# A graph network's two layers: each node's last edge, when it comes from the node itself, is taken from the node's own row instead of being gathered

## The diff under test

For each node VectorE compares the last entry of its list (place deg - 1, if that is below 64) with the node's own number; `fself` is 1 where they are the same, and the edge count used from there on is one less for these nodes. In layer 0 the mean adds `fself` times the node's own h. In layer 1 the message of that edge is computed for a whole tile, one tile ahead: ScalarE copies h, TensorE transposes it, multiplies it with both halves of We1 and with We2, ScalarE applies relu and sigmoid and scales h by the gate and by `fself`. TensorE then adds it to the sum ahead of the first chunk, and VectorE's copy that starts the running maximum becomes a maximum with it. The row kept for each node grows from 256 to 260 words to hold `fself`.

```diff
-    OWN = H + 2 * D
+
+    B_AT = 4
+    X_AT = B_AT + H
+    H_AT = X_AT + D
+    OWN = H_AT + D
...
+        own_h = hot_b[:, 0:2 * D].bitcast(F32)
+        own_m = hot_b[:, 2 * D:4 * D].bitcast(F32)
+        own_hT = hot_b[0:D + 1, 4 * D:4 * D + 2 * P].bitcast(F32)
+        own_act = hot_b[0:H, 4 * D + 2 * P:4 * D + 4 * P].bitcast(F32)
...
+            st.link(v.tensor_scalar(last_at[:, :], deg[:, :], -1.0, None, ALU.add))
+            st.link(v.tensor_scalar(last_node[:, :], last_at[:, :], 0.0, float(RUN - 1), ALU.max, ALU.min))
+            st.link(v.tensor_tensor(last_node[:, :], last_node[:, :], last_at[:, :], ALU.is_equal))
+            st.link(v.scalar_tensor_tensor(out=last_node[:, :], in0=q_node[:, 0:T], scalar=1.0, in1=last_node[:, :],
+                                           op0=ALU.add, op1=ALU.mult))
+            st.link(v.tensor_scalar(last_node[:, :], last_node[:, :], -1.0, None, ALU.add))
...
-            def sort_tiles(tiles_at, next_at, h, count, tails, stored=None):
-                st.link(v.tensor_tensor(valid[:, :, :], bc_mid(iota_run[:, :], THALF), bc(deg[:, tiles_at], RUN),
+            def sort_tiles(tiles_at, tile_at, next_at, h, count, tails, stored=None):
+
+                wait_alone(v, s_land[h], count)
+                for k in range(THALF):
+                    one = tile_at(k)
+                    st.done(v.scalar_tensor_tensor(out=valid[:, k, :], in0=iota_run[:, :], scalar=last_at[:, one],
+                                                   in1=runs[:, h, k, :], op0=ALU.is_equal, op1=ALU.mult,
+                                                   accum_out=last_src[:, k:k + 1]))
+                st.wait_alone()
+                st.link_alone(v.tensor_tensor(fself[:, tiles_at], last_src[:, :], last_node[:, tiles_at], ALU.is_equal))
+                st.link_alone(v.tensor_tensor(deg[:, tiles_at], deg[:, tiles_at], fself[:, tiles_at], ALU.subtract))
+                st.link_alone(v.tensor_tensor(valid[:, :, :], bc_mid(iota_run[:, :], THALF), bc(deg[:, tiles_at], RUN),
                                         ALU.is_lt))
-                wait_alone(v, s_land[h], count)
...
-            SORT = 1 + 1 + 7 * (WINDOW // 8) + 7 * (WINDOW // 8 - 1) + 10
+            SORT = THALF + 2 + 1 + 1 + 7 * (WINDOW // 8) + 7 * (WINDOW // 8 - 1) + 10
...
+                wait_alone(v, s_xh[c], q * 48 + 48)
+                st.link(v.scalar_tensor_tensor(out=sum3[:, :], in0=xh[:, c, D:2 * D],
+                                               scalar=fself[:, bass.ds(q * 2 + c, 1)], in1=sum3[:, :],
+                                               op0=ALU.mult, op1=ALU.add))
...
+                v.tensor_copy(node[:, c, 0:1], fself[:, bass.ds(q * 2 + c, 1)]).then_inc(s_h1, 1)
...
-                v.tensor_copy(run_max[:, :], chunk_max[:, :]).then_inc(s_acc, 1)
+                wait_alone(v, s_om, i + 1)
+                v.tensor_tensor(run_max[:, :], chunk_max[:, :], own_m[:, :], ALU.max).then_inc(s_acc, 1)
...
+            def own_copy(i):
+
+                if not isinstance(i, int) or i:
+                    act.wait_ge(s_om, i)
+                act.activation(own_h[:, :], own[:, bass.ds(i & 3, 1), H_AT:H_AT + D].rearrange("p a b -> p (a b)"),
+                               ACT.Copy).then_inc(s_own_copies, 1)
+
+            def own_transposed(i):
+                act.wait_ge(s_own_products, i * 3 + 1)
+                act.activation(own_hT[0:D, :], ps_h[0:D, P:2 * P], ACT.Copy).then_inc(s_own_copies, 1)
+
+            def own_hidden(i):
+                act.wait_ge(s_own_products, i * 3 + 2)
+                act.activation(own_act[:, :], ps_h[:, 2 * P:3 * P], ACT.Relu).then_inc(s_own_copies, 1)
+
+            def own_message(i):
+
+                act.wait_ge(s_own_products, i * 3 + 3)
+                act.activation(own_gate[:, 0:1], ps_h[:, 3 * P:3 * P + 1], ACT.Sigmoid, bias=be2_col[:, 0:1]
+                               ).then_inc(s_ogate, 1)
+                act.wait_ge(s_ogate, i * 2 + 1)
+                act.activation(own_gate[:, 1:2], own[:, bass.ds(i & 3, 1), 0:1].rearrange("p a b -> p (a b)"), ACT.Copy,
+                               scale=own_gate[:, 0:1]).then_inc(s_ogate, 1)
+                act.wait_ge(s_ogate, i * 2 + 2)
+                act.activation(own_m[:, :], own_h[:, :], ACT.Copy, scale=own_gate[:, 1:2]).then_inc(s_om, 1)
...
+                if next_it is not None:
+                    wait_alone(act, s_own, i * 16 + 32)
+                    own_copy(i + 1)
...
                 gate_of(before + 1)
+                if next_it is not None:
+                    own_transposed(i + 1)
...
                     copy_b(i + 1)
+                    own_hidden(i + 1)
...
+                    own_message(i + 1)
                     gate_of(before + n)
...
+            def own_transpose(i):
+                wait_alone(pe, s_own_copies, i * 3 + 1)
+                pe.transpose(ps_h[0:D, P:2 * P], own_h[:, :], ident[:, :]).then_inc(s_own_products, 1)
+
+            def own_products(i):
+                wait_alone(pe, s_own_copies, i * 3 + 2)
+                pe.matmul(ps_h[:, 2 * P:3 * P], w_ab[:, 0:H], own_hT[:, :], start=True, stop=False)
+                pe.matmul(ps_h[:, 2 * P:3 * P], w_ab[:, H:2 * H], own_hT[:, :], start=False, stop=True).then_inc(s_own_products, 1)
+
+            def own_score(i):
+                wait_alone(pe, s_own_copies, i * 3 + 3)
+                pe.matmul(ps_h[:, 3 * P:3 * P + 1], own_act[:, :], we2_col[:, :], start=True, stop=True).then_inc(s_own_products, 1)
+
+            def chunk_sum(w, first=None):
+
                 wait_alone(pe, s_msg, w + 1)
+                if first is not None:
+                    wait_alone(pe, s_om, first + 1)
+                    pe.matmul(ps_sum[:, 0:D], ident[:, :], own_m[:, :], start=True, stop=False, skip_group_check=True)
                 for k in range(SLOTS):
-                    last = pe.matmul(ps_sum[:, 0:D], ident[:, :], msg[:, k, :], start=first and k == 0, stop=False,
+                    last = pe.matmul(ps_sum[:, 0:D], ident[:, :], msg[:, k, :], start=False, stop=False,
                                      skip_group_check=True)
                 last.then_inc(s_msgf, 1)
...
+            def tile(i, before_it, next_it):
 
                 slots, slots_before, n, before = walk.tile()
+                if next_it is not None:
+                    own_transpose(next_it)
                 if before_it is not None:
                     sum_transposes(before_it, before)
-                chunk_sum(before, first=True)
+                chunk_sum(before, first=i)
                 if before_it is not None:
                     hidden(before_it)
                 for e in range(1, ECHUNKS):
                     chunk_sum(before + e)
                 if before_it is not None:
                     output(before_it)
+                if next_it is not None:
+                    own_products(next_it)
+                    own_score(next_it)
```

More of the change, by code:

```diff
@@ L202, in gnn_kernel @@
         rdeg = sb("rdeg", [P, T])
+        fself = sb("fself", [P, T])
+        last_src = sb("last_src", [P, THALF])
+        own_gate = sb("own_gate", [P, 2])
+        we2_col = sb("we2_col", [H, 1])
         ctl = sb("ctl", [1, T, 10], I32)
@@ L314, in gnn_kernel @@
         normed = sb("normed", [P, D])
-        node = sb("node", [P, 2, H + 2 * D + H])
+        node = sb("node", [P, 2, OWN + H])
         node_id = sb("node_id", [P, 2, 1], I32)
@@ L323, in gnn_kernel @@
         xacc = sb("xacc", [P, D])
+        last_at, last_node = h2T[:, 0:T], catT[:, 0:T]
+        own_h = hot_b[:, 0:2 * D].bitcast(F32)
+        own_m = hot_b[:, 2 * D:4 * D].bitcast(F32)
+        own_hT = hot_b[0:D + 1, 4 * D:4 * D + 2 * P].bitcast(F32)
+        own_act = hot_b[0:H, 4 * D + 2 * P:4 * D + 4 * P].bitcast(F32)
         own_f = own[:, :, :].rearrange("p a w -> p (a w)")
@@ L467, in gnn_kernel @@
         s_msgf = sem("s_msgf")
+        s_hotfree = sem("s_hotfree")
+        s_own_copies = sem("s_own_copies")
+        s_own_products = sem("s_own_products")
+        s_ogate = sem("s_ogate")
+        s_om = sem("s_om")
         s_hid = sem("s_hid")
@@ L545, in gnn_kernel @@
         X_DMAS = 16 * 2
-        W_DMAS = 16 * 14
+        W_DMAS = 16 * 15
         H0_DMAS = 16 * (1 + 2 * TITER)
@@ L897, in _ @@
             st.done(v.memset(hT[D:D + 1, :], 1.0))
+            st.done(v.memset(node[:, :, 0:B_AT], 0.0))
             st.done(v.memset(srt[:, :, :, RUN:SROW], 0))
@@ L1057, in stage_sorted @@
                 wait_alone(v, s_srt, count)
-            SORT = 1 + 1 + 7 * (WINDOW // 8) + 7 * (WINDOW // 8 - 1) + 10
+            SORT = THALF + 2 + 1 + 1 + 7 * (WINDOW // 8) + 7 * (WINDOW // 8 - 1) + 10
             for h in range(2):
-                sort_tiles(slice(h * THALF, (h + 1) * THALF), slice((2 + h) * THALF, (3 + h) * THALF), h, 16 * THALF,
-                           2 * h + 1)
+                sort_tiles(slice(h * THALF, (h + 1) * THALF), lambda k: slice(h * THALF + k, h * THALF + k + 1),
```

(73 more changed lines are left out.)

## What the kernel has to compute

```python
h = max(layernorm(x), 0)                       # layer 0
mean = segment_sum(h[src], dst) / max(deg, 1)
x = x + relu(h @ W_self + mean @ W_neigh + b)

h = max(layernorm(x), 0)                       # layer 1
xs = h[src]
hid = relu(concat([xs, h[dst]], 1) @ We1 + be1)
m = sigmoid(hid @ We2 + be2) * xs
m_sum, m_max = segment_sum(m, dst), segment_max(m, dst)
x = x + h + relu(concat([m_max, m_sum, h], 1) @ Wn1 + bn1) @ Wn2 + bn2
```

## Where the time went without the edit

| | before |
|---|---|
| median of 3 runs | 5728.38 us |
| the profiled execution | 5726.75 us, span 5725.0 us |
| busy PE / DVE / ACT / POOL | 65% / 74% / 33% / 72% |
| granted TensorE clock, 600 to 2300 us | 0.97 |
| granted TensorE clock, from 2500 us on | 0.50 |
| sort (from some 200 to 450 us) | DVE busy 248 of the 300 us from 300 to 600 |
| early gathers | 971.1 to 2423.8 us, 780 instructions |
| gathers of layer 1 | 2441.9 to 5574.7 us, 2,496 instructions |
| 2440 to 3200 us | 607 POOL instructions, DVE busy 543 us |
| 4800 to 5400 us | 481 POOL instructions, DVE busy 492 us, PE 432 us |
| 5400 to 5575 us | 130 POOL instructions, DVE busy 141 us |

### Its profile

The page is one execution under the profiler, slowest core; times in us unless marked ns, Lnnn a source line. Parts: engine busy times, 40 slices in busy tenths (PEclk is TensorE's granted clock), DMA queues, the critical chain, the costliest instruction groups (busy, mean ns, idle before and its releaser), DMA issues.

```text
span 5725.0 us, 110353 instructions
## 1 busy us (share of the span) xinstructions
PE 3697.4 (65%) x25175; PEld 3357.8 (59%) x25176; DVE 4245.4 (74%) x9019; ACT 1897.6 (33%) x4035; POOL 4137.6 (72%) x3884
## 2 busy tenths in 40 slices
PE   0001888988888888645565666666666767777771
PEld 0001788888888887545555555556555666666660
DVE  5788778877777777467777777777787778888881
ACT  6101777877777777401111111111111111111110
POOL 5243656788888888777777777777777777777766
PEclk9999999999999999855555555555555555555555
DMA  7210112333333333443333333333333334334440
GB/s 235 75 36 14 25 39 63 123 124 122 123 125 124 124 121 124 137 106 111 107 105 113 113 111 113 111 113 111 119 113 117 119 113 124 118 119 126 124 113 22
DMA packets 402218, 611.87 MB, mean 107 GB/s; under 512 B 191933, under 2 KB 274979, under 8 KB 402107
## 3 DMA queue, kind: packets, MB, share of 16 engines
q0 software_dynamic: 182688, 377.75, 23.0%
q1 hardware_dynamic: 150357, 130.12, 7.1%
q10 hardware_dynamic: 69094, 103.21, 5.7%
HBM read 470.99 MB, written 118.43 MB: 103 GB/s over the span
## 4 chain that ended last, share of the span: by engine, by line
POOL 42%; issue 20%; PE 14%; DVE 12%; DMA 4%; DVEq 2%; ACTq 2%; ACT 2%; POOLq 1%; SPq 0%; PEld 0%
POOL counts_f L572 20%; POOL extra_f L572 16%; PE ps_acc L1785 5%; POOL records L594 2%; PE ps_acc L1884 2%; DMA counts_f<-hA_table,stage 2%; DVE msg L1443 2%; DVE act_w L1432 2%; PE ps_acc L1815 1%; POOL own_rows L618 1%; PE ps L1807 1%; DVE chunk_max L1448 1%; DMA counts_f<-counts_f 1%; POOL out_dram L717 1%; DVE pre L1037 1%
## 5 line engine op out<-in xcount | busy, mean ns | idle before, releaser
L572 POOL DMA_INDIRECT counts_f<-hA_table,stage x2496 | 2360.2, 946 | 784.3 <-issue 747.6
L1785 PE MATMUL ps_acc<-msg,ident 128*128 128x64 f32 (+1 forms) x4974 | 1229.6, 427 | 1007.0 <-DVE msg L1443 1007.0
L1785 PEld LDWEIGHTS ps_acc<-msg,ident 128*128 128x128 f32 x4974 | 1115.2, 328 | 1112.8 <-DVE msg L1443 1111.1
L1601 ACT ACTIVATE counts_f<-ps 128x784 bf16<-128x784 f32 x1568 | 1267.9, 823 | 435.3 <-PE ps L1807 367.7
L572 POOL DMA_INDIRECT extra_f<-hA_table,estage x780 | 1083.2, 1389 | 237.7 <-issue 233.4
L1815 PE MATMUL ps_acc<-pieces_f,counts_f 128*128 128x192 bf16 x9604 | 1037.6, 249 | 3.0 <-issue 3.0
L1807 PE MATMUL ps<-hot 128*128 128x196 bf16 x6272 | 826.8, 256 | 237.4 <-ACT counts_f L1601 151.0
L1693 ACT ACTIVATE ps<-z,be_col 128x4 f32<-128x4 f32 x854 | 228.1, 267 | 2208.1 <-DVE z L1438 1941.6
L1426 DVE TENSOR_TENSOR pre<-counts_f,ps 128x512 f32 (+1 forms) x854 | 585.7, 686 | 473.7 <-SPq L864 302.2
L1815 PEld LDWEIGHTS ps_acc<-pieces_f,counts_f 128*128 128x128 bf16 x9604 | 899.4, 139 | 4.9 <-issue 3.6
L1807 PEld LDWEIGHTS ps<-hot 128*128 128x128 bf16 x6272 | 542.8, 99 | 326.0 <-issue 299.7
(11 more groups left out here) (244 smaller groups left out, 3228.1 us busy)
## 6 DMA issues: line engine op xcount, KB each, us to landing
early_rows<-extra_f SPq DMA_DIRECT2D x196, 384.0 KB, 2.3
counts_f<-early_rows ACTq DMA_DIRECT2D x98, 768.0 KB
counts_f<-hA_table,stage POOLq DMA_INDIRECT x2496
counts_f<-counts_f SPq DMA_DIRECT2D x78, 288.0 KB, 2.6
own<-own_rows ACTq DMA_DIRECT2D x98, 128.0 KB
extra_f<-hA_table,estage POOLq DMA_INDIRECT x780
hA_table<-node ACTq DMA_DIRECT2D x98, 96.0 KB
sorted_rows<-srt SPq DMA_DIRECT2D x14, 252.0 KB, 2.6
```

Source lines behind the costliest of these rows:

```text
L572: return pool.indirect_dma_start(to, None, table, bass.IndirectOffsetOnAxis(ap=idx, axis=axis))
L1601: act.activation(counts[:, c, nodes, :].rearrange("p (b h) t -> p b (h t)", h=2), ps_pairs[g & 1][:, :].rearrange("p (b w) -> p b w", b=BA ...
L1785: return pe.matmul(ps_sum[:, 0:D], ident[:, :], rows, start=False, stop=False, skip_group_check=True)
```

## Expected

GpSimd's gathers were taken to set layer 1's pace, with little room left in VectorE's chain. Layer 1's -40 us and layer 0's +45 us sum to near zero: 5735 us predicted, range 5660 to 5800.

## Measured

Run time went down by 0.67%.

The kernel takes 5687.92 us (median of 8 runs, 5683.89 to 5692.91) against 5727.29 us before (8 runs). The ratio is 0.9933, with a 95% interval from 0.9922 to 0.9944: faster by 0.67%, where 0.13% slower was forecast. The profiled execution took 5688.71 us, its span is 5686.5 us.

The account below looks back on a forecast made before the run.

Parts of the forecast that it names:

- VectorE's small operations in layer 0: Layer 0's mean and new h: two small operations per tile, partly covered by GpSimd's slower gathers, cost 10 to 15 us.
- The sort: Layer 0's sort on VectorE: seven small operations and two more for each of 14 halves, costing about 33 us.
- Layer 1: Layer 1 overall: early tiles gain 65 us, the middle comes out even, the last 28 lose 15 to 45; about -40 us.
- 96 gathers fewer: Layer 1's GpSimd gathers: 75 groups of 32 instead of 78, at 1.26 us a gather, about 120 us saved.
- TensorE's added products: Layer 1, ahead of the third chunk's sum: five more products per tile, 2.5 to 3.5 us more chain against 0.7 saved.

Follow-up runs that it names:

- run 139: Not a label: "In that run 139 operations" counts operations in the kernel before with only the mean's operation added, multiplying by zeros; 5673.09 us, ratio 0.9904.

## Afterwards

### Why the prediction was wrong: a longer pause of VectorE shortened GpSimd's gathers

The kernel went from 5727.29 to 5687.92 us, 39 us or 0.67% faster. The forecast was 5735 us, with 5660 to 5800 as its range and a chance of 0.40 for faster: the time lies in the range, the direction was missed.

**The main cause.** The operation that the change adds to layer 0's mean gives the kernel 55 us that have nothing to do with what it computes. Put alone into the kernel before, multiplying by zeros, it brought the time to 5673.09 us (-55); taken out of the changed kernel, it brought the time to 5744.0 us (+56). With everything else of the change but this operation the kernel was 0.26% slower than before. Layer 0 counts edges with large bf16 comparisons on VectorE (one-hot operations, in pairs), and beside them GpSimd gathers 780 times 128 rows for layer 1. These early gathers set the pace of the stage, and their duration depends on VectorE: 0.95 us for one that begins ahead of a one-hot operation, 1.94 us for one that begins 0.10 us into it. The added operation widens the pause between two one-hot pairs from 1.01 to 1.41 us in the rounds compared, enough for one more gather per tile to begin in time: 122 of the 780 took 1.7 us or more, 213 before. The average of the gathers fell from 1,389 to 1,317 ns, their stage from 1452.7 to 1397.9 us. The same operation at another place of the tile's step gave nothing back: the kernel took 5739.2 us, 11 us more than before, and the stage 1460.0 us.

**The step that failed.** The prediction counted VectorE's small operations in layer 0 as a cost of 10 to 15 us, covered for the most part by GpSimd's gathers of 1,415 ns. It took that duration as a given. The rows held a hint: the same instruction takes 946 ns in layer 1 and 1,389 ns here, 0.44 us more, and the traces show that this excess falls on the gathers that begin while a one-hot operation runs. Whoever moves VectorE's operations moves it too. The term came out at -46 us (the stage -54.8, and 8.8 lost ahead of it) instead of +10 to +15.

**The sort: right, a little small.** Nine more operations in each of 14 halves were put at 33 us (126 of them at the 285 ns named make 36); with the sort's additions alone the kernel was 39.5 us slower, and no later stage gave it back.

**Layer 1: right in its mechanism, nearly right in size.** The forecast was 96 gathers fewer, worth 120 us if nothing opposed, and about -40 us after TensorE's added products. The count was exact (2,400 instead of 2,496 gathers) and the stage became 31.1 us shorter. The mechanism is the one named: VectorE works through a tile's edges in chunks and has one message buffer, and TensorE puts the next tile's products ahead of its sum of the third chunk's messages, which frees that buffer. In a late tile of the kernel after (timeline, TensorE and VectorE: start, duration, engine, line; in brackets the idle time before and its releaser):

```profile
5014.48 0.64 PE L2012 MATMUL ps_y<-own,ident 128*128 x2
...
5014.91 0.74 PE L1973 MATMUL ps<-hot,w_ab 65*128 65x128 f32 x2
...
5015.44 0.64 PE L1974 MATMUL ps<-hot,w_ab 65*128 65x128 f32 x2
...
5016.54 0.56 PE L1978 MATMUL ps<-we_col,hot 128*128 128x1 f32 x2 [0.46 <-ACT hot L1753]
...
5018.10 2.79 PE L1871 MATMUL ps_acc<-msg,ident 128*128 x8 [1.00 <-issue]
...
5020.82 0.69 PE L2037 MATMUL ps_acc<-zeros 1*128 1x64 f32 x2
...
5021.89 0.42 DVE L1490 TENSOR_TENSOR msg<-counts_f,ps 128x256 f32<-128x256 f32 x1 [4.67 <-PE ps_acc L2037]
```

The products (L1973, L1974) and the score (L1978), with ScalarE's relu between them, come ahead of the sum (L1871, L2037); the message at 5021.89 has waited 4.67 us for it. But not all of this wait is new. The kernel before waits at the same place, for ScalarE's gate, though TensorE's sum (L1785) follows the node update (L1909) at once:

```profile
5025.82 0.63 PE L1909 MATMUL ps_y<-own,ident 128*128 x2
...
5026.25 0.64 PE L1785 MATMUL ps_acc<-msg,ident 128*128 x2
...
5030.11 0.27 ACT L1693 ACTIVATE ps<-z,be_col 128x4 f32<-128x4 f32 x1 [2.66 <-issue]
...
5030.68 0.42 DVE L1443 TENSOR_TENSOR msg<-counts_f,ps 128x256 f32<-128x256 f32 x1 [2.12 <-ACT ps L1693]
```

At this message, the fourth of a tile, VectorE waited 192.9 us for ScalarE and 1.4 us for TensorE in all before, and 345.5 us for TensorE after. All waits ahead of messages grew from 278.3 to 469.8 us, 2.0 us a tile, where 2.5 to 3.5 us were estimated. Where VectorE used to wait for rows anyway it costs nothing: the wait for landed rows fell from 302.2 to 139.6 us, and from 3500 to 4500 us GpSimd ran 801 gathers in both kernels. In the late tiles it does cost: from 4800 to 5400 us it ran 432 where it ran 481 before; from 4800 to 5500 us it waited 94 us for TensorE to free ring places, 15 us before. With the computation of the message left out, TensorE's products and ScalarE's steps both, 71 us came back (5616.86 us), and the gathers' stage fell to 3029.5 us. That run also shows that the gathers saved are worth 103 us (3132.8 - 3029.5), not 120: they cost 1.25 us each with their issue, as before, but GpSimd's waits for anything else than its own issue grew from 37 to 52 us. TensorE's granted clock is 0.50 in layer 1 in both kernels, its 1.2 GHz level, so the added products are paid at that level.

**The sum.** By the runs the sort's +39.5 us and the mean's operation's -55, and by the trace layer 1's -31, give -47; measured are -39. In the trace the rest lies in layer 0: without the mean's operation the changed kernel's early stage takes 1459.9 us against 1452.5 with the sort's additions alone, 7 us more. The copy of the node's flag and the wider row are what is left to cause that; neither was run alone, so this share stays argued. It is small: the same stage took 1397.9 us in the changed kernel and 1393.7 us in the one that differs from it in layer 1 alone.

**What stays open.** Why the stage is shorter with the operation alone in the old kernel (1386.1 us) than inside the change (1397.9 us) was not separated either. The copy of the flag, of 0.145 us, lengthens another pause, which could turn a gather either way; that is not shown. How the cost of the message in layer 1 divides between TensorE and ScalarE is open too.

### What to carry to other kernels

When an instruction of one engine lasts longer in one stage than in another (here 1.39 against 0.95 us), its duration is no constant to sum with: find which engine stretches it, and judge a change by where its operations fall in time, not by their length. In this kernel GpSimd's gathers are short when they begin in a pause between VectorE's large bf16 operations, so a pause 0.4 us longer was worth more than it cost, and an empty operation at the place in question is a cheap test for that. Work that an engine does in its idle time costs the wait it puts ahead of the next hand-over: look for a single buffer behind it, and place it where the consumer waits for something else anyway. And when a new wait takes the place of an old one, only the difference counts.

### What the runs showed of the hardware

- An operation of 0.29 us on VectorE, multiplying by zeros, made a kernel of 5.7 ms 55 us faster, because GpSimd's next gather began 0.18 us ahead of the following one-hot operation (0.98 us) and not 0.10 us behind it (1.94 us).
- The edge is sharp. In the kernel before, 26 gathers begin up to 0.04 us behind the start of a one-hot operation and take 0.94 to 0.95 us; all that begin 0.06 us or more behind it end 0.80 to 0.87 us after the operation's end. One that begins 0.04 us behind takes 0.94 us, and the operation 1.29 instead of 1.22 us; one that begins 0.07 us behind takes 1.96 us, as in these lines of the timeline near 1111 and 1405 us:

```profile
1111.65 1.29 DVE L1270 TENSOR_TENSOR hot<-val,iota_lo 128x2048 bf16<-128x2048 bf16 x1
1111.69 0.94 POOL L572 DMA_INDIRECT extra_f<-hA_table,estage  x1 [0.30 <-issue]
...
1405.16 1.21 DVE L1270 TENSOR_TENSOR hot<-val,iota_lo 128x2048 bf16<-128x2048 bf16 x1
1405.23 1.96 POOL L572 DMA_INDIRECT extra_f<-hA_table,estage  x1 [0.30 <-issue]
```

- A gather that begins ahead of a one-hot operation does not hold that operation up: with the mean's operation alone added, the gather at 1408.41 us takes 0.98 us, and the one-hot operation that begins 0.18 us later its usual 1.22. In that run 139 operations of 128x2048 begin 0.1 to 0.9 us behind the start of a gather, and all take 1.21 to 1.23 us.
